# Two routing stages as one over three groups of tiles, a convolution that adds into the stream, and gate-edge puts moved

## What was changed

"route" and "rt" become one stage `routing`. It normalises, transposes and multiplies tile by tile as before, and forms one-hot rows, ranks and slot numbers in three groups of tiles (10, 10 and 5), each followed by the scatters of its tiles. The convolution "c1" adds into `X` itself in place of clearing and filling `ACC`. The maximum over partitions in the 4-head attention goes through TensorE in place of GpSimd. The last five tiles of each projected table are stored one by one. The puts are split 16 in `routing`, 190 in "ex", 14 in "p2" (after its gathers) and 36 in "p3". Extra spare rows of `X`, a shared buffer in the opening, and semaphores are left out below; `turn` and `multiply` of `routing` do what those of `project` do.

```diff
-PUTS = (28, 40, 226)
+PUTS = (16, 206, 220)
...
-                    for i in range(TURNS):
+                    for i in range(TURNS - 1):
                         sp.wait_ge(s_out, U * (i + 1))
                         if first == "attention":
                             sp.wait_ge(s_one, i + 1)
                         sp.dma_start(table.rearrange("(t p) c -> p t c", p=P)[:, U * i:U * i + U, :],
                                      m.ACC[:, U * i:U * i + U, 0:width]).then_inc(s_dma, 16)
-                    sp.wait_ge(s_dma, 16 * TURNS)
+                    if first == "attention":
+                        sp.wait_ge(s_one, TURNS)
+                    for t in range(T - U, T):
+                        sp.wait_ge(s_out, t + 1)
+                        sp.dma_start(table.rearrange("(t p) c -> p t c", p=P)[:, t, :], m.ACC[:, t, 0:width]).then_inc(s_dma, 16)
+                    sp.wait_ge(s_dma, 16 * (TURNS - 1 + U))
 
             @block.vector
...
-                    put_edges(pool, m, cut[i], cut[i + 1], s_put)
+                    if first != "combine":
+                        put_edges(pool, m, cut[i], cut[i + 1], s_put)
+                if first == "combine":
+                    put_edges(pool, m, lo, hi, s_put)
                 if hi > lo:
                     pool.wait_ge(s_put, 16 * (hi - lo))
...
-def convolve(nc, m, name, table, extra):
+def convolve(nc, m, name, table, extra, into, fresh):
...
-                v.memset(m.ACC[:], 0.0).then_inc(s_zero, 1)
-                v.wait_ge(s_zero, 1)
+                if fresh:
+                    v.memset(into[:], 0.0).then_inc(s_zero, 1)
+                    v.wait_ge(s_zero, 1)
...
-                    v.tensor_tensor(m.ACCX[:, ds(t, 1), 0:D], m.ACCX[:, ds(t, 1), 0:D],
+                    v.tensor_tensor(into[:, ds(t, 1), 0:D], into[:, ds(t, 1), 0:D],
                                     m.ps[:, p:p + 1, 0:D], ALU.add).then_inc(s_add, 1)
...
+    def tensor(self, pe, m):
+        if self.H == 1:
+            return
+        H = self.H
+        pe.wait_ge(self.s_top, 1)
+        pe.transpose(m.ps[0:H, 6, 0:P], self.top[:], m.ident[:]).then_inc(self.s_turn, 1)
+        pe.wait_ge(self.s_diag, 1)
+        pe.matmul(m.ps[:, 7, 0:H], m.ones[0:H, :], self.diag[:], start=True, stop=True).then_inc(self.s_wide, 1)
 
     def gpsimd(self, pool):
+        if self.H > 1:
+            return
         pool.wait_ge(self.s_top, 1)
...
-        v.wait_ge(self.s_tops, 1)
+        if H > 1:
+            v.wait_ge(self.s_turn, 1)
+            step(v.tensor_reduce(self.flat[:], m.ps[0:H, 6, 0:P], X_, ALU.max))
+            step(v.tensor_scalar(self.diag[:], m.ident[0:H, 0:H], self.flat[:, 0:1], None, ALU.mult))
+            v.sem_inc(self.s_diag, 1)
+            v.wait_ge(self.s_wide, 1)
+            step(v.tensor_copy(self.tops[:], m.ps[:, 7, 0:H]))
+        else:
+            v.wait_ge(self.s_tops, 1)
...
-def route(nc, m, A, w, b2, b1r, b1):
+def routing(nc, m, A, w, b2, b1r, b1):
+    GROUPS = ((0, 10), (10, 20), (20, T))
+    RANKS = 3
+    TURNED = (5, 6, 7)
+    SHOW = (13, 23)
...
             @block.gpsimd
             def _(pool):
                 pool.iota(node[:], [[P, T]], base=NEXP * CAP, channel_multiplier=1,
                           allow_small_or_imprecise_dtypes=True).then_inc(s_io, 1)
-                put_edges(pool, m, PUTS[0], PUTS[1], s_eput)
-                pool.wait_ge(s_idx, 1)
-                for t in range(T):
-                    pool.indirect_dma_start(
-                        out=m.slots[:, :], out_offset=bass.IndirectOffsetOnAxis(ap=idx[:, t:t + 1], axis=0),
-                        in_=m.XN[:, t, :], in_offset=None).then_inc(s_put, 16)
+                put_edges(pool, m, 0, PUTS[0], s_eput)
+                for g, (a, b) in enumerate(GROUPS):
+                    pool.wait_ge(s_idx, g + 1)
+                    for t in range(a, b):
+                        pool.indirect_dma_start(
+                            out=m.slots[:, :], out_offset=bass.IndirectOffsetOnAxis(ap=idx[:, t:t + 1], axis=0),
+                            in_=m.XN[:, t, :], in_offset=None).then_inc(s_put, 16)
                 pool.wait_ge(s_put, 16 * T)
-                pool.wait_ge(s_eput, 16 * (PUTS[1] - PUTS[0]))
+                pool.wait_ge(s_eput, 16 * PUTS[0])
 
...
+                root(0)
+                for t in range(U):
+                    scale(t)
+                root(1)
+                for t in range(T):
+                    if t % U == 2 and t // U + 2 < TURNS:
+                        root(t // U + 2)
+                    if t + U < T:
+                        scale(t + U)
+                    turn(t)
+                    if t == 7:
+                        act.wait_ge(s_bt, 1)
+                        act.copy(b1[:], m.ps[:, RANKS, 0:NEXP * HID // P]).then_inc(s_bc, 1)
                 act.wait_ge(s_l, 1)
                 act.activation(tmp[:], L[:], ACT.Exp).then_inc(s_e, 1)
-                act.wait_ge(s_bt, 1)
-                act.copy(b1[:], m.ps[:, 7, 0:NEXP * HID // P])
 
...
+                def rank(g):
+                    n = GROUPS[g][1] - GROUPS[g][0]
+                    pe.wait_ge(s_oh, g + 1)
+                    if g == 0:
+                        pe.wait_ge(s_bc, 1)
+                    oh = ohs[g][:].rearrange("p (e t) -> p e t", e=NEXP)
+                    run = runs[g][:].rearrange("p (e t) -> p e t", e=NEXP)
+                    out = m.ps[:, RANKS, 0:NEXP * n].rearrange("p (e t) -> p e t", e=NEXP)
+                    pe.matmul(out, m.upper[:], oh[:, :, 1:n + 1], start=True, stop=False)
+                    pe.matmul(out, m.ones[:], run[:, :, 0:n], start=False, stop=True).then_inc(s_rank, 1)
+                for t in range(T):
+                    turn(t)
+                    if t >= 2:
+                        multiply(t - 2)
+                    if t == 5:
+                        pe.wait_ge(s_b1, 16)
+                        pe.transpose(m.ps[:, RANKS, 0:NEXP * HID // P], b1r[:], m.ident[0:NEXP * HID // P, 0:NEXP * HID // P]).then_inc(s_bt, 1)
+                    if t in SHOW:
+                        rank(SHOW.index(t))
+                multiply(T - 2)
+                multiply(T - 1)
+                rank(2)
 
             @block.vector
+                for g in range(len(GROUPS)):
+                    step(v.memset(masks[g][:], 1.0))
+                    step(v.memset(masks[g][:].rearrange("p (e t) -> p e t", e=NEXP)[:, :, 0:1], 0.0))
+                step(v.memset(ohs[0][:].rearrange("p (e t) -> p e t", e=NEXP)[:, :, 0:1], 0.0))
+                for i in range(TURNS):
...
+                    v.wait_ge(s_sq, i + 1)
+                    v.wait_ge(s_cp, 2 * i + 2)
+                    v.reciprocal(r, r).then_inc(s_rc, 1)
...
+                def place(g):
+                    v.wait_ge(s_log, b)
+                    step(v.tensor_tensor(Lg, m.ps[:, g, 0:NEXP * n].rearrange("p (t e) -> p e t", e=NEXP),
+                                         bias[:].rearrange("p (e o) -> p e o", o=1).broadcast_to(eb), ALU.add))
+                    step(v.tensor_reduce(top[:, a:b], Lg.rearrange("p e t -> p t e"), X_, ALU.max))
+                    step(v.tensor_tensor(oh, Lg, over(top), ALU.is_equal))
+                    io8 = m.iota[:, 0:NEXP].rearrange("p (e o) -> p e o", o=1).broadcast_to(eb)
+                    step(v.scalar_tensor_tensor(out=oh, in0=oh, scalar=-float(NEXP), in1=io8, op0=ALU.mult, op1=ALU.add))
+                    step(v.tensor_reduce(ex[:, a:b], oh.rearrange("p e t -> p t e"), X_, ALU.min))
+                    step(v.tensor_tensor(oh, oh, over(ex), ALU.is_equal))
+                    step(v.tensor_tensor_scan(runs[g][:], masks[g][:], ohs[g][:], 0.0, ALU.mult, ALU.add))
+                    v.sem_inc(s_oh, 1)
+                    step(v.tensor_scalar(ex[:, a:b], ex[:, a:b], float(NEXP), None, ALU.add))
+                    step(v.tensor_scalar(ex[:, a:b], ex[:, a:b], float(CAP), -1.0, ALU.mult, ALU.add))
+                    step(v.tensor_tensor(Lg, Lg, over(top), ALU.subtract))
+                    v.wait_ge(s_rank, g + 1)
+                    step(v.tensor_tensor(tmp[:, :, a:b], m.ps[:, RANKS, 0:NEXP * n].rearrange("p (e t) -> p e t", e=NEXP), oh, ALU.mult))
+                    step(v.tensor_reduce(pos[:, a:b], tmp[:, :, a:b].rearrange("p e t -> p t e"), X_, ALU.add))
+                    step(v.tensor_scalar(kept[:, a:b], pos[:, a:b], float(CAP), None, ALU.is_le))
+                    step(v.scalar_tensor_tensor(out=a_[:, a:b], in0=pos[:, a:b], scalar=float(CAP), in1=ex[:, a:b], op0=ALU.min, op1=ALU.add))
+                    step(v.tensor_copy(m.gidx[:, a:b], a_[:, a:b]))
+                    if g == 0:
+                        v.wait_ge(s_io, 1)
+                    step(v.tensor_tensor(a_[:, a:b], a_[:, a:b], node[:, a:b], ALU.subtract))
+                    step(v.tensor_tensor(a_[:, a:b], a_[:, a:b], kept[:, a:b], ALU.mult))
+                    step(v.tensor_tensor(a_[:, a:b], a_[:, a:b], node[:, a:b], ALU.add))
```

(111 more changed lines are left out.)

68 lines of the change are left out of this document (32 added, 36 removed).

## The program it belongs to

```python
x = x + graph_conv(graph_conv(layernorm(x), W1), W2)        # 100000 edges
h = layernorm(x)
logits = h @ gate_w + gate_b                                # 8 experts
idx = argmax(softmax(logits)); prb = max(softmax(logits))
one_hot = jax.nn.one_hot(idx, 8)
pos = (cumsum(one_hot, axis=0) * one_hot).sum(-1) - 1       # rank of the node in its expert
kept = pos < C                                              # C = 489 slots per expert
buf[idx, pos] = h                                           # scatter into expert slots
ybuf = relu(buf @ w1 + b1) @ w2 + b2
x = x + ybuf[idx, min(pos, C - 1)] * (prb * kept)
# then a 4-head attention over edges (its softmax uses a bound from max over nodes of es),
# a 1-head attention, and a gated mixture over 32768 gate edges
```

## Baseline

| quantity | before |
| --- | --- |
| time, median of 3 (lowest to highest) | 3077.93 us (3076.98 to 3081.2) |
| profiled execution: time / span | 3077.52 us / 3075.7 us |
| granted TensorE clock, mean | 0.849 |
| PE busy | 2135.3 us (69%) |
| POOL (GpSimd) busy | 2085.5 us (68%), 2169 instructions |
| DVE (VectorE) busy | 1675.9 us (54%) |
| ACT (ScalarE) busy | 570.5 us (19%) |
| indirect DMAs of the edges: convolutions, attentions | 750.3 us and 752.4 us busy, 784 each |
| puts of gate edges | 256.8 us busy, 256 |

### Profiler output for the unedited kernel

One profiled execution on the slowest core, in us unless ns is written; L12 is line 12 of the kernel. 1 busy time (PEld: TensorE's weight loads), 2 busy tenths in 40 slices (PEclk: granted clock), 3 DMA queues, 4 the chain that ended last, 5 costly groups with the idle time before them and its releaser, 6 DMA issues. The chain is left out here.

```text
span 3075.7 us, 43691 instructions
## 1 busy us (share of the span) xinstructions
PE 2135.3 (69%) x9278; PEld 1651.1 (54%) x9279; DVE 1675.9 (54%) x5770; ACT 570.5 (19%) x2023; POOL 2085.5 (68%) x2169
## 2 busy tenths in 40 slices
PE   2576666477766646994477677654666776999996
PEld 0465545355555543673365555544555556677774
DVE  6554443754344332213576766657666566566667
ACT  1000000200000031121365555540000003221121
POOL 4777777377777767776477777657777772677750
PEclk9998888788788857997788888878988887999998
DMA  5333333433333322323445545424445543222213
GB/s 153 102 105 104 104 106 104 144 113 105 105 105 104 102 87 81 111 94 51 126 131 131 133 130 130 115 67 132 129 131 132 131 129 104 67 58 60 43 15 110
DMA packets 175048, 321.76 MB, mean 105 GB/s; under 512 B 47557, under 2 KB 116739, under 8 KB 174571
## 3 DMA queue, kind: packets, MB, share of 16 engines
q0 software_dynamic: 94816, 217.12, 27.2%
q1 hardware_dynamic: 75204, 95.27, 9.9%
q10 hardware_dynamic: 4934, 8.35, 0.8%
HBM read 286.59 MB, written 34.00 MB: 104 GB/s over the span
## 5 line engine op out<-in xcount | busy, mean ns | idle before, releaser
L480 POOL DMA_INDIRECT c_G<-support,src_t x784 | 750.3, 957 | 310.0 <-issue 237.6
L480 POOL DMA_INDIRECT t_G<-atable,src_t x784 | 752.4, 960 | 281.0 <-issue 237.9
L1065 PE MATMUL ps<-c_G,c_S 128*128 x2240 | 633.3, 449 | 327.2 <-SPq L462 178.0
L1065 PEld LDWEIGHTS ps<-c_G,c_S 128*128 128x128 f32 x2240 | 503.8, 229 | 456.5 <-issue 367.3
L1366 PE MATMUL ps<-t_G,t_S 128*128 x1120 | 312.0, 438 | 73.0 <-DVE t_S L1288 72.9
L1366 PE MATMUL ps<-t_M,t_S 128*128 128x260 f32 x1120 | 330.9, 458 | 37.4 <-DVE t_M L1310 25.2
L1914 POOL DMA_INDIRECT la_G<-gtable,last_lst x280 | 272.9, 974 | 91.4 <-issue 85.0
L1025 DVE TENSOR_SCALAR c_S<-iota,c_dw 128x128 f32 x1120 | 309.0, 365 | 42.8 <-DVE c_dw L1022 42.8
L965 POOL DMA_INDIRECT fsorted<-rec,put x256 | 256.8, 1003 | 94.2 <-issue 79.6
L1366 PEld LDWEIGHTS ps<-t_G,t_S 128*128 128x128 f32 x1120 | 239.6, 220 | 118.3 <-issue 78.2
L1366 PEld LDWEIGHTS ps<-t_M,t_S 128*128 128x128 f32 x1120 | 251.6, 231 | 89.0 <-issue 41.5
(11 more groups left out here) (360 smaller groups left out, 2350.8 us busy)
## 6 DMA issues: line engine op xcount, KB each, us to landing
t_rows<-drows SPq DMA_DIRECT2D x112, 224.0 KB, 3.3
ew<-in_L_ffn_w_dram SPq DMA_DIRECT2D x16, 1024.0 KB
c_G<-support,src_t POOLq DMA_INDIRECT x784, 2.8
t_G<-atable,src_t POOLq DMA_INDIRECT x784, 2.9
la_rows<-frows SPq DMA_DIRECT2D x20, 448.0 KB
support<-ACC SPq DMA_DIRECT2D x10, 640.0 KB, 3.3
ymix<-la_ys SPq DMA_DIRECT2D x8, 640.0 KB, 4.1
la_G<-gtable,last_lst POOLq DMA_INDIRECT x280
```

The source lines that it names most:

```text
L480: pool.indirect_dma_start(out=G[:, b % DEPTH, j, :], out_offset=None, in_=table[:, :], in_offset=bass.IndirectOffsetOnAxis(ap=m.src[:, b, ...
L1065: ins = pe.matmul(m.ps[:, p, 0:D], S[:, p, j, :], G[:, ds(b[p] % DEPTH, 1), j, :], start=(j == 0), stop=(j == B - 1))
```

## Forecast, written ahead of the run

The prediction took GpSimd's queue of indirect DMAs to limit three stages where the change acts. It summed 30 (scatters) - 5 (expert puts) + 6 (maximum) + 2 (stores) = 33 us, giving 3045 us, range 3036 to 3054 us.

## Timing with the edit

Faster: a run takes 0.71% less time than it did.

| quantity | before | changed |
| --- | --- | --- |
| time, median (lowest to highest, runs) | 3077.62 us (3076.98 to 3081.2, 4) | 3057.57 us (3054.62 to 3059.35, 4) |
| ratio, 95% interval | | 0.9929 (0.9915 to 0.9943) |
| profiled execution: time / span | 3077.52 / 3075.7 us | 3059.35 / 3057.5 us |
| granted TensorE clock, mean | 0.849 | 0.853 |

A forecast was written before the change was run, and what follows sets the result against it.

The forecast's parts named there:

- First scatter about 29 us into the stage, scatters 30 us earlier: Merged routing stage: 9 us filling, 14 us tiles, 6 us one-hots, ranks and short steps before scattering; 30 us gained.
- Four more puts in the expert stage cost 5 us: Expert stage: 186 puts run gapless at 1.30 us each to about the stage's end, so 190 lose 5 us.
- Moving the 4-head attention's maximum over partitions from GpSimd to TensorE gains 6 us: 4-head attention: removes GpSimd's 5.96 us of waiting and 0.38 us of work at the maximum; 6 us gained.
- Six more puts in the third projection fill slack: Projection p3, before the second attention: six added puts fall into slack, with no cost in the sum.
- Single-tile stores give 2 us in all: Ends of the projections: storing the last tiles singly gains perhaps 2 us.
- Adding into the stream and dropping the clear give nothing more in the convolution: Convolution: adding into X and not clearing ACC is VectorE work beside a GpSimd-limited stage; no further gain.

## Review

### Why the prediction missed: one gain moved, one slack was not there

The main cause of the gain is that the scatters of 25 tiles, 31.6 us of GpSimd's queue, now run beside the tiles still being ranked. The stretch from the second convolution's last gather to the expert stage fell from 105.8 to 72.9 us, by 32.9 us. Putting all tiles in one group, with the merged stage kept, gave 18.6 us of that back: the first scatter started 44.8 us into the stage in place of 26.2, and the kernel took 3072.76 us in place of 3057.57. The rest came with the merge of the two stages: a barrier, a separate add and 24 puts fewer ahead of the scatters. In the kernel before, ready scatters stood 3.9 us behind puts; beyond that no run tells these apart.

Of the forecast's steps:

- *First scatter about 29 us into the stage, scatters 30 us earlier.* Right, and a little low in the gain: 26.2 us and 32.9 us. The second group's slot numbers were forecast about 42 us in and came 38.8 us in; GpSimd waited 0.36 us for them.
- *Four more puts in the expert stage cost 5 us.* Right: the stage grew from 251.0 to 256.3 us on average over five traces, and with 186 puts in place of 190 it fell back to 251.0.
- *Moving the 4-head attention's maximum over partitions from GpSimd to TensorE gains 6 us.* This is the step that failed. The 4-head attention did get shorter, by 6.6 us on average, but the 1-head attention, which keeps its maximum on GpSimd, got longer by 6.5. The 5.96 us ahead of the first maximum had been read as that instruction's price; it is a price of the first one after an iota, and the later one, which before started without a wait, now pays 6.12 us. The kernel before with that part of the change alone had a ratio of 1.0004 (0.9996 to 1.0013). The trace of before shows it already: its second maximum starts with no idle time ahead of it.
- *Six more puts in the third projection fill slack.* Missed by 3 us: the projection grew from 53.5 to 56.5 us. With 30 puts it was back at 53.5, but with 36 puts and the last five tiles stored in one DMA it was back at 53.7 too. The loss needs both parts of the change, which the forecast had priced apart. With single stores the last put landed 4.6 to 5.4 us after its issue, with one whole store 2.3 us after it, and in all five traces with 36 puts the next stage's first gather came 4.5 us after that landing.
- *Single-tile stores give 2 us in all.* Right in the sum and not in how it comes: from ScalarE's last copy to the next stage the first two projections got 2.2 and 1.6 us shorter, the third 1.7 us longer (part of the 3 us above). With whole stores the kernel took 3055.33 us, no slower than the changed one, so no net gain of the single stores is shown.
- *Adding into the stream and dropping the clear give nothing more in the convolution.* Right: its gathers span 490.7 to 490.8 us in three traces of the kernel before and 490.7 to 491.4 us in six with the change. A fourth trace with the old convolution had 492.3 us.

Without the maximum's 6 us and with the projection's 3 us, the forecast's sum of 33 becomes 24 us, inside the measured 17.5 to 26.2. The traces' own sum is 25.1 us. A gain of 24 us would be 3053.6 us, just inside the range; the median lies 4 us above that, and no run shows where those 4 us belong. They are no larger than the spread of the single times of the changed kernel, 3054.62 to 3059.35 us.

The Trainium skill, GPSIMD Engine Reference, Instruction dispatch, says that the first call of a freshly loaded kernel on this engine costs about 6 us for loading its code, with no instruction in the profile to show it. The traces agree in size (5.75 to 6.14 us ahead of the maximum, with no instruction to fill them); that the wait is a load of code no run here shows. In the traces the price also comes back: with an extra maximum between the two convolutions, the next iota was 7.0 us late and the maximum after that waited 6.14 us again.

### What to carry to other kernels

Ask of a costly gap ahead of an instruction whether it belongs to the instruction or to its being first of its kind; the test is the next instance in the same trace, and if that one has no gap, removing the first moves the cost. Where a queue of fixed-price issues limits a stage, its start is worth more than its length. Group the work ahead of it so that the first entries are ready early, and size the groups so that each is ready as the last one drains. A filler on such a queue is paid in full as soon as it ends last (four puts more were 5 us), so count it against the stage's end and not against the engine's idle share. And count it to the landing of its transfer: six puts that fitted between large stores cost 3 us once small stores were issued beside them.

### What the runs showed of the hardware

- GpSimd waits about 6 us at a maximum over partitions that follows an iota, and an iota that followed a maximum came 7 us late, with hundreds of indirect DMAs between them. A maximum that follows a maximum, with indirect DMAs and small memsets between, starts with no such wait (0.32 us of work). The wait can be put into idle time: one unused maximum behind the iota cost 0.9 us there and brought the 1-head attention's gathers from 501.2 to 493.9 us.
- The last stage, the same instructions in every kernel, took 514.9 to 525.5 us over ten traces, at mean granted clocks of 0.90 down to 0.88. Two profiles that differ by a few us in such a stage say nothing of a change; two more traces of before settled it.
- Five stores of one tile each let the next stage start 1.6 to 2.2 us sooner after ScalarE's last copy than one store of five tiles in the first two projections (3.3 and 3.6 us in place of 5.4 and 5.2). In the third they gain nothing with 30 puts (5.8 us beside 5.2 to 5.9) and lose with 36 (7.1 to 7.9 us in place of 6.0).
- The last of 36 puts in the third projection landed 2.3 us after its issue beside whole stores and 4.6 to 5.4 us after it beside five single-tile stores. Where puts ended the third projection, the next stage's first gather came 4.5 us after the last landing; where stores ended it, 1.5 us.
